# Attention scores for the maximum: four one-bank slots instead of two two-bank slots, and another order of the score matmuls

### What is the reference?

```python
def _attention(x, Wq, Wk, Wv, Wo):
    B, L, D = x.shape
    H = N_HEADS
    dh = D // H
    scale = np.sqrt(dh).astype(np.float32)
    q = (x @ Wq.T).reshape(B, L, H, dh)
    k = (x @ Wk.T).reshape(B, L, H, dh)
    v = (x @ Wv.T).reshape(B, L, H, dh)
    attn = jnp.einsum('blhd,bmhd->bhlm', q, k) / scale
    p = jax.nn.softmax(attn, axis=-1)
    o = jnp.einsum('bhlm,bmhd->blhd', p, v).reshape(B, L, D)
    return o @ Wo.T
x = x + _attention(_tc_rmsnorm(x, t, g1w, g1b, b1w, b1b), Wq, Wk, Wv, Wo)
return x + _swiglu(_tc_rmsnorm(x, t, g2w, g2b, b2w, b2b), gate_w, hid_w, out_w)
```

### Which lines change?

The two slots of two banks become four slots of one bank. A score matmul for the maximum fills one slot and is released by itself; VectorE reduces 512 scores at a time instead of 1024, into four partial maxima per query instead of two, so the number of these reductions doubles to 64 in a stage. Within a period the 16 score matmuls no longer stand as pairs of one kind: `ORDER` gives their sequence, which begins with one for the maximum and ends with one for the exp. The number of matmuls, their shapes, the PSUM taken, `sT` and the products with V stay as they were.

```diff
-    PAIRS = HG * QT * (L // CH) // 2
-    EARLY = 6
-    REST = PAIRS - EARLY
+    KC = L // CH
+    MAXES = HG * QT * KC
+    EARLY = 12
+    REST = MAXES - EARLY
     PERIODS = MT // 2
-    PER = PAIRS // PERIODS
+    PER = MAXES // PERIODS
     EXPS = MT * HG
+    MSLOTS = 4
+    ORDER = ("max", "exp", "max", "exp", "exp", "max", "exp", "max", "max", "max", "exp", "exp",
+             "max", "exp", "max", "exp")
...
-        part = rig.sb("part", [P, HG * QT, 2])
+        part = rig.sb("part", [P, HG * QT, KC])
...
-        smax = rig.ps("smax", [P, 2, 2, CH])
+        smax = rig.ps("smax", [P, MSLOTS, CH])
...
                     dve.wait_ge(smax_ready, item + 1)
-                    dve.tensor_reduce(part[:, k // 2, k % 2:k % 2 + 1], smax[:, slot, :, :],
-                                      AX_XY, ALU.max).then_inc(smax_free, 1)
+                    dve.tensor_reduce(part[:, k // KC, k % KC:k % KC + 1], smax[:, slot, :],
+                                      AX_X, ALU.max).then_inc(smax_free, 1)
...
-                dve.sem_inc(smax_free, 2)
-                for x in range(PAIRS):
-                    reduce(x, x % 2, x)
-                negate(0, PAIRS - 1)
+                dve.sem_inc(smax_free, MSLOTS)
+                for x in range(MAXES):
+                    reduce(x, x % MSLOTS, x)
+                negate(0, MAXES - 1)
...
                     pe.wait_ge(smax_free, item + 1)
-                    for half in range(2):
-                        kc = 2 * r + half
-                        mm = pe.matmul(smax[:, slot, half, :],
-                                       qbuf[0:ROWS, c % 4, h, q * P:(q + 1) * P],
-                                       kbuf[0:ROWS, c // CPB % 2, h, kc * CH:(kc + 1) * CH],
-                                       start=True, stop=True)
-                    mm.then_inc(smax_ready, 1)
+                    pe.matmul(smax[:, slot, :], qbuf[0:ROWS, c % 4, h, q * P:(q + 1) * P],
+                              kbuf[0:ROWS, c // CPB % 2, h, kc * CH:(kc + 1) * CH],
+                              start=True, stop=True).then_inc(smax_ready, 1)
...
-                        for step in range(PER):
-                            x = p * PER + step
-                            if x < REST and rest >= 1:
-                                scores(c + 1, EARLY + x, item + at, (item + at) % 2)
-                                at += 1
-                            elif x >= REST and rest >= 2:
-                                scores(c + 2, x - REST, item + at, (item + at) % 2)
-                                at += 1
-                            for n_s in range(2 * x, 2 * x + 2):
+                        x, n_s = p * PER, p * 2 * HG
+                        for step in ORDER:
+                            if step == "exp":
                                 scores_T(c, n_s)
+                                n_s += 1
+                            else:
+                                if x < REST and rest >= 1:
+                                    scores(c + 1, EARLY + x, item + at, (item + at) % MSLOTS)
+                                    at += 1
+                                elif x >= REST and rest >= 2:
+                                    scores(c + 2, x - REST, item + at, (item + at) % MSLOTS)
+                                    at += 1
+                                x += 1
```

More of the change, by code:

```diff
@@ L333, in attend @@
     DEN_PERIOD = 3
-    BEFORE = PAIRS + 1 + EARLY
-    ITEMS = PAIRS + 2
+    BEFORE = MAXES + 1 + EARLY
+    ITEMS = MAXES + 2
     with ExitStack() as ctx:
@@ L429, in send_rows @@
                 def send_rows(c, item):
-                    sp.wait_ge(smax_free, item + 3)
+                    sp.wait_ge(smax_free, item + MSLOTS + 1)
                     sp.dma_start(qbuf[ROWS:AUG, c % 4, :, :].bitcast(F32)
@@ L466, in _ @@
                     load_v(0, quarter)
-                send_rows(0, PAIRS + 2)
+                send_rows(0, MAXES + 2)
                 for c in range(STAGES):
@@ L481, in add_pair @@
                         if c > 1:
-                            pool.wait_ge(smax_free, den_item(c - 1) + 3)
+                            pool.wait_ge(smax_free, den_item(c - 1) + MSLOTS + 1)
                         out = total[:, c % 2, j, :, :]
@@ L545, in reduce @@
                     dve.wait_ge(smax_ready, item + 1)
-                    dve.tensor_reduce(part[:, k // 2, k % 2:k % 2 + 1], smax[:, slot, :, :],
-                                      AX_XY, ALU.max).then_inc(smax_free, 1)
+                    dve.tensor_reduce(part[:, k // KC, k % KC:k % KC + 1], smax[:, slot, :],
+                                      AX_X, ALU.max).then_inc(smax_free, 1)
                 def negate(s, item):
-                    dve.wait_ge(smax_free, item + 3)
+                    dve.wait_ge(smax_free, item + MSLOTS + 1)
                     dve.tensor_reduce(negmax[:, :].bitcast(F32R), part[:, :, :], AX_X, ALU.max,
@@ L560, in copy_rows @@
                     dve.wait_ge(smax_ready, item + 1)
-                    dve.tensor_copy(rows[:, :], smax[0:HG * QT, slot, 0, 0:P])\
+                    dve.tensor_copy(rows[:, :], smax[0:HG * QT, slot, 0:P])\
                         .then_inc(smax_free, 1)
@@ L567, in copy_den @@
                     dve.wait_ge(smax_ready, item + 1)
-                    dve.tensor_copy(den_sb[:, :], smax[:, slot, 0, :]).then_inc(smax_free, 1)
+                    dve.tensor_copy(den_sb[:, :], smax[:, slot, :]).then_inc(smax_free, 1)
                 def invert(piece, item):
                     if piece == 0:
-                        dve.wait_ge(smax_free, item + 3)
+                        dve.wait_ge(smax_free, item + MSLOTS + 1)
                     cols = slice(piece * P, (piece + 1) * P)
@@ L581, in chunk @@
                         if p == PERIODS - 1 and rest >= 1:
-                            copy_rows(c + 1, item + at, (item + at) % 2)
+                            copy_rows(c + 1, item + at, (item + at) % MSLOTS)
                             at += 1
@@ L585, in chunk @@
                             if x < REST and rest >= 1:
-                                reduce(item + at, (item + at) % 2, EARLY + x)
+                                reduce(item + at, (item + at) % MSLOTS, EARLY + x)
                                 at += 1
@@ L590, in chunk @@
                             elif x >= REST and rest >= 2:
-                                reduce(item + at, (item + at) % 2, x - REST)
+                                reduce(item + at, (item + at) % MSLOTS, x - REST)
                                 at += 1
                         if p == DEN_PERIOD and c > 0:
-                            copy_den(c - 1, item + at, (item + at) % 2)
+                            copy_den(c - 1, item + at, (item + at) % MSLOTS)
                             den_at = item + at
@@ L598, in chunk @@
                             invert(p - DEN_PERIOD - 1, den_at)
-                dve.sem_inc(smax_free, 2)
-                for x in range(PAIRS):
-                    reduce(x, x % 2, x)
-                negate(0, PAIRS - 1)
+                dve.sem_inc(smax_free, MSLOTS)
+                for x in range(MAXES):
+                    reduce(x, x % MSLOTS, x)
+                negate(0, MAXES - 1)
                 for x in range(2):
-                    reduce(PAIRS + x, (PAIRS + x) % 2, x)
-                copy_rows(0, PAIRS + 2, (PAIRS + 2) % 2)
+                    reduce(MAXES + x, (MAXES + x) % MSLOTS, x)
+                copy_rows(0, MAXES + 2, (MAXES + 2) % MSLOTS)
                 for x in range(2, EARLY):
-                    reduce(PAIRS + 1 + x, (PAIRS + 1 + x) % 2, x)
+                    reduce(MAXES + 1 + x, (MAXES + 1 + x) % MSLOTS, x)
                 for c in range(STAGES):
@@ L611, in _ @@
                 last = den_item(STAGES - 1) + 1
-                copy_den(STAGES - 1, last, last % 2)
+                copy_den(STAGES - 1, last, last % MSLOTS)
                 for piece in range(QT):
@@ L629, in scores @@
                         pe.wait_ge(q_in[c % 4], (c // 4 + 1) * 48)
-                    h, q, r = x // (2 * QT), x // 2 % QT, x % 2
-                    if c % CPB == 0 and x % (2 * QT) == 0:
+                    h, q, kc = x // (QT * KC), x // KC % QT, x % KC
+                    if c % CPB == 0 and x % (QT * KC) == 0:
                         pe.wait_ge(k_in[c // CPB % 2][h], (c // CPB // 2 + 1) * 48)
                     pe.wait_ge(smax_free, item + 1)
-                    for half in range(2):
-                        kc = 2 * r + half
-                        mm = pe.matmul(smax[:, slot, half, :],
-                                       qbuf[0:ROWS, c % 4, h, q * P:(q + 1) * P],
-                                       kbuf[0:ROWS, c // CPB % 2, h, kc * CH:(kc + 1) * CH],
-                                       start=True, stop=True)
-                    mm.then_inc(smax_ready, 1)
+                    pe.matmul(smax[:, slot, :], qbuf[0:ROWS, c % 4, h, q * P:(q + 1) * P],
```

(38 more changed lines are left out.)

### Where does the old version spend its time?

How to read it: one execution, slowest core, us unless ns; L and a number is a source line. 1 busy time by engine, 2 the same in 40 slices (tenths; PEclk the granted TensorE clock), 3 DMA queues, 4 the chain that set the end, 5 groups by cost and what they waited for, 6 DMA issues and landing times. The chain is left out here.

```text
span 3313.1 us, 38607 instructions
## 1 busy us (share of the span) xinstructions
PE 3152.1 (95%) x14960; PEld 2020.4 (61%) x14960; DVE 1991.5 (60%) x1796; ACT 1421.9 (43%) x2501; POOL 1620.2 (49%) x540
## 2 busy tenths in 40 slices
PE   5999699999999999999999997699999998999999
PEld 4777255455555555555554552478888876888887
DVE  4554678878778788787887871653333347333332
ACT  2221066666666666666666665321111124111111
POOL 2000188888888888888888887312111202212110
PEclk9999599999999999999999998799999999999999
DMA  4444468787777777877878756311000030101001
GB/s 155 176 169 161 103 130 172 155 169 164 163 166 162 166 165 160 167 162 165 170 159 166 145 121 134 134 39 39 20 19 19 32 140 19 39 20 38 19 0 51
DMA packets 120945, 376.87 MB, mean 114 GB/s; under 512 B 11328, under 2 KB 28496, under 8 KB 94048
## 3 DMA queue, kind: packets, MB, share of 16 engines
q0 software_dynamic: 30064, 210.86, 30.7%
q1 hardware_dynamic: 90736, 164.02, 17.1%
HBM read 114.53 MB, written 58.72 MB: 52 GB/s over the span
## 5 line engine op out<-in xcount | busy, mean ns | idle before, releaser
L546 DVE TENSOR_REDUCE p_part<-p_smax 128x1 f32<-128x1024 f32 x1024 | 1185.4, 1217 | 261.8 <-PE p_smax L636 256.9
L532 ACT ACTIVATE p_prob<-p_sT 128x512 f32<-128x512 f32 x2048 | 1081.3, 599 | 580.9 <-PE p_sT L623 567.7
L489 POOL TENSOR_TENSOR p_pair_sum<-p_prob 128x2048 f32<-128x2048 f32 x192 | 882.3, 4595 | 132.0 <-ACT p_prob L532 103.8
L636 PE MATMUL p_smax<-p_kbuf,p_qbuf 96*128 96x512 f32 x2048 | 740.2, 444 | 36.9 <-DMA p_ones<-in_ones 29.8
L1073 PE MATMUL p_bank<-p_h,p_w_part 128*128 128x512 f32 x3072 | 720.0, 390 | 0.0
L623 PE MATMUL p_sT<-p_qbuf,p_kbuf 97*128 97x512 f32 x2048 | 667.0, 403 | 5.0 <-ACT p_prob L532 3.6
L1073 PEld LDWEIGHTS p_bank<-p_h,p_w_part 128*128 128x128 f32 x3072 | 576.6, 188 | 125.8
L636 PEld LDWEIGHTS p_smax<-p_kbuf,p_qbuf 96*128 96x128 f32 x2048 | 331.3, 193 | 408.2 <-DVE p_part L546 281.3
L656 PE MATMUL p_o_ps<-p_prob,p_vbuf 128*32 128x512 f32 x4096 | 493.6, 600 | 0.0
L623 PEld LDWEIGHTS p_sT<-p_qbuf,p_kbuf 97*128 97x128 f32 x2048 | 385.5, 189 | 165.5 <-ACT p_prob L532 85.7
L991 DVE TENSOR_TENSOR p_act_sb<-p_bank,p_act_sb 128x512 f32<-128x512 f32 x128 | 88.5, 692 | 559.9 <-ACT p_act_sb L902 559.9
(11 more groups left out here) (77 smaller groups left out, 1469.9 us busy)
## 6 DMA issues: line engine op xcount, KB each, us to landing
p_total<-p_pair_sum POOLq DMA_DIRECT2D x192, 1024.0 KB, 7.1
qk_scr<-p_out_qk SPq DMA_DIRECT2D x128, 256.0 KB, 2.2
p_kbuf<-qk_scr SPq DMA_DIRECT2D x96, 256.0 KB, 7.7
p_qbuf<-qk_scr SPq DMA_DIRECT2D x96, 256.0 KB, 7.5
p_scratch<-in_w_blocks SPq DMA_DIRECT2D x16, 1536.0 KB, 6.1
p_xc<-in_xT POOLq DMA_DIRECT2D x8, 1024.0 KB, 9.0
v_scr<-p_out_v SPq DMA_DIRECT2D x32, 256.0 KB, 2.3
p_vbuf<-v_scr SPq DMA_DIRECT2D x32, 256.0 KB, 8.3
```

Of the source, the lines that this page charges most:

```text
L489: pool.tensor_tensor(out, prob[:, at, :, :], prob[:, at + 1, :, :], ALU.add).then_inc(pair_added, 1)
L532: act.activation(prob[:, i % TILES, h, :], sT[:, s_bank(n), :], ACT.Exp, scale=SCALE).then_inc(exp_done, 1)
L546: dve.tensor_reduce(part[:, k // 2, k % 2:k % 2 + 1], smax[:, slot, :, :], AX_XY, ALU.max).then_inc(smax_free, 1)
L636: mm = pe.matmul(smax[:, slot, half, :], qbuf[0:ROWS, c % 4, h, q * P:(q + 1) * P], kbuf[0:ROWS, c // CPB % 2, h, kc * CH:(kc + 1) * CH], ...
```

### How long did it take before?

| | before |
|---|---|
| median of three runs | 3319.98 us |
| profiled execution, its own time | 3314.82 us |
| span of the profiled execution | 3313.1 us |
| TensorE matmul busy (with modelled ends) | 3152.1 us, 95% |
| VectorE busy | 1991.5 us, 60% |
| GpSimd busy | 1620.2 us, 49% |
| ScalarE busy | 1421.9 us, 43% |
| mean granted TensorE clock | 0.975 of full speed |

### What happened to the run time?

New time over old: 0.9784, so faster.

The kernel after takes 3246.51 us (median of five runs, 3245.61 to 3251.93) against 3318.55 us (median of five, 3314.74 to 3321.37): 0.9784 of before, 95% interval 0.9771 to 0.9798, or 72 us less. The spans of the two profiled executions are 3313.1 and 3245.9 us, 67.2 us apart, with a mean granted clock of 0.975 in both.

The account below looks back on a forecast made before the run. TensorE and VectorE were taken to hold each other up in turn: 2.8 us more VectorE work against 4.9 us less idle time nets 2.1 us a stage, 67 us, less 3 us for first maxima: 3255 us, range 3205 to 3320.

Parts of the forecast that it names:

- The direction and the size: Whole kernel: faster, 3255 us, 8 times in 10 within 3205 to 3320 us; faster by over 0.2% with 0.78.
- VectorE's work as a term of the sum: Attention stages: 64 reductions of 0.62 us instead of 32 of 1.15 add 2.8 us a stage to VectorE, on the path.
- 4.9 us less idle time of VectorE a stage: Attention stages: some 0.6 us of VectorE's idle time a period, 4.9 us a stage, should go.
- 0.2 us from the first matmul releasing VectorE alone: Each period, after the V products: the first score matmul alone releases VectorE, taking away 0.2 us of idle time.
- TensorE's 8.3 us of waiting a stage for a slot: Attention stages before the change: TensorE waits 65.1 us for a slot in the profiled stretch, 8.3 us a stage.
- 3 us more for the first stage's maxima: Before the stages: making the first maxima costs about 3 us more.
- GpSimd's additions as the next bound, near 47.6 us a stage: Attention stages: GpSimd waits for exps only 3.4 us a stage, so its additions would bind there, about 3215 us in all.
- The way to slower, by a half reduction of 0.69 us: Attention stages: half reductions as long as an isolated copy add 7.4 us a stage, about 3400 us; slower had 0.14.

### Why was the prediction right, and which of its steps was not?

A stage has eight periods, each 16 score matmuls of TensorE, eight of them for the maxima that VectorE reduces, and then the products with V. The main cause of the 72 us is the hand-off of the slots for the maximum's scores between TensorE and VectorE. Before, VectorE could start only when two matmuls had filled a slot, kept it 1.155 us, and TensorE's fourth pair of a period waited for two such reductions: the scores of each period took 4.31 us. With four one-bank slots and the old order alone the kernel took 3262.2 us, 57 us less than before, and the scores 4.04 us. The kernel before with its reductions cut to half their length, and nothing else changed, ran the scores in the same 4.04 us, so the time for which VectorE kept the slots was what held TensorE. The new order on the old slots took 3388.6 us, 69 us more than before. On the new slots it brings 15.7 us more: 0.07 us in most periods, and 0.23 us (4.24 to 4.01) in the one behind the denominators' sums, where with the old order TensorE still waited 0.41 us for a slot. The 0.07 us go with ScalarE being waited for twice a period instead of three times; that is read from the timelines, and no run shows it by itself.

- **The direction and the size** (faster, 3255 us, range 3205 to 3320): right; measured 3246.5 us. Predicted were 2.1 us a stage, and the stages gave 65.2 us / 32 = 2.04.
- **VectorE's work as a term of the sum** (64 half reductions, 2.8 us more a stage, "on the path"): this step failed. The reduction's length was right, 0.61 us where 0.62 was worked out, and the work grew by 2.0 us a stage. But it isn't on the path inside the stages: with every reduction of the kernel after cut to 256 scores the stages took 1559.7 instead of 1565.3 us, 0.18 us a stage, while VectorE's work fell by 13.6 us a stage.
- **4.9 us less idle time of VectorE a stage**: it fell by 3.5, from 9.5 to 6.0 us. As VectorE's busy and idle time are two shares of one stage, their sum came near the truth though neither sets it; both terms were some 40% too large, and that their difference was hit so closely (2.1 for 2.04 us) is in part luck. The sum that holds is that of TensorE's scores: 4.31 to 3.97 us in seven of a stage's eight periods, of which in most of them 0.27 is the slot hand-off and 0.07 the order, less what a slower start of the next stage gave back.
- **0.2 us from the first matmul releasing VectorE alone**: the mechanism is real, and half of the story. With the new slots in the old order (4.04 us) and that undone, the scores were back at 4.21 us (3291.9 us in all); with only the return of slots in one-bank grain undone, a term that the prediction didn't have, at 4.20 to 4.21 us too (3297.5 us).
- **TensorE's 8.3 us of waiting a stage for a slot**: too much was read into that figure. True waits for a slot were 0.21 and 0.35 us a period, 4.5 us a stage; the rest is the 0.84 us behind the V products, which stays, and is put down to "issue" once VectorE is done early.
- **3 us more for the first stage's maxima**: the wrong way; the stages began 5.1 us earlier. Before, VectorE waited for two-bank slots there too, filled at a granted clock of 0.50; after, it works without a gap, 0.60 us per 512 scores instead of 0.65.
- **GpSimd's additions as the next bound, near 47.6 us a stage**: not reached, at 49.2 us, but nearer. GpSimd waited for the exps only 7.6 us in 400 us, 0.9 us a stage, where before it was 3.4. That TensorE and ScalarE's two short waits set the period now is read from the timeline; no run took them away.
- **The way to slower, by a half reduction of 0.69 us**: it didn't come. One after another they take 0.61 us; 0.69 us is one by itself.

The Trainium skill, "Perfetto Trace Analysis", section "Optimizing Scalar/DVE Operations", says that where these engines aren't saturated but cause bubbles on others, breaking up instructions may allow work to be completed sooner. This case agrees: VectorE was busy 325 of 400 us before and 351 after, and with the order kept, splitting its reductions took off 57 us.

### What carries over to other kernels?

Where two engines pass buffers to and fro, look at the chain of one round (fill, hold, return, fill) rather than at either engine's total work: the same memory cut into more, smaller slots shortens both the fill and the hold, and can gain though the consumer's work grows. Both ends have to use the finer grain; with either end still working in pairs half of the gain or more was lost. An order tuned for fine slots can cost on coarse ones (69 us here), so the two are to be judged together, and a quick way to see whether a consumer is on the path is to halve its work and look at which stretch moves.

### What did the runs show of the hardware?

- Splitting a reduction costs little: one after another, four of 1024 elements out of PSUM took 4.62 us and eight of 512 took 4.88, so the fixed part of one is 2 x 0.610 - 1.155 = 0.065 us, though a single one is shown with 1.217 and 0.681 us. From start to start the traces have 1.131, 0.597 and, with the reductions of the kernel after halved, 0.331 us for 1024, 512 and 256 elements; both steps give a fixed part of 0.06 us. The Trainium skill, "Perfetto Trace Analysis", section "Optimizing Scalar/DVE Operations", gives about 125 ns of overhead for this engine on PSUM; these rows show about half of it, and they decide.
- The small transfer of the maxima into the queries' added row took longer to land after the change, 5.7 us (median) instead of 4.6, and now just delays the next stage's first score: from 1000 to 1400 us eight of eight waited for it, where before three did, up to 1.6 us with the 0.84 us behind the V products among it. What makes it slower was not tried.
- GpSimd's additions became slower by themselves, 4.70 instead of 4.59 us, while the DMA engines' share rose from 0.79 to 0.83. Why was not tried.
